# A MetaFormer layer on one core: each job of each engine gets its place in the step order from a table, in place of a first step and a pitch for each stage

## The chip, the cores and the metric

The kernel runs on one core of a Trainium2 chip. The metric is the time of one execution on the device, in microseconds, of which several runs give a median. TensorE is called PE below, VectorE DVE, ScalarE ACT, GpSimd POOL and SyncE SP.

## The reference, cut to what matters

For each of 32 images of 256 channels x 4096 tokens (float32):

```python
def conv(x, w1, b1, w2, b2):            # x normalised over its channels before
    pooled = x.mean(axis=(2, 3))
    h = relu(pooled @ w1.T + b1)
    delta = 2 * sigmoid(einsum('koh,bh->bko', w2, h) + b2[None]) - 1
    a, b = [1, 0] + delta[..., 0::2], [1, 0] + 0.5 * delta[..., 1::2]
    return max(x[:, None] * a[..., None, None] + b[..., None, None], axis=1)

def ffn(x, wr, br, w1, b1, w2, b2):     # x: tokens x channels, normalised over its channels
    weights = (einsum('bsd,do->bso', x, wr) + br)[..., 0]
    sel_idx = top_k(weights, 2048)[:, :2047]
    y = (gelu(sel @ w1 + b1) @ w2 + b2) * w_sel[..., None]   # sel = the chosen tokens
    return zeros.at[sel_idx].set(y) + x

x = x + conv(layernorm_channels(x), ...)
t = tokens(x)
t = t + ffn(layernorm(t), ...)
```

So half of the tokens of each image, those with the largest router weight, go through a 256 to 1024 to 256 network.

## The kernel before, in words

**Images and periods.** The work is software-pipelined over images. A period is 32 steps (`STEPS`), and in each step PE does one 128-row slice of the network for 512 chosen tokens: `first_product` (L608, 6 matmuls of 512 columns, float32 split into a high and a low part) for step s, and `second_product` (L620, 6 matmuls) for step s - 3 (`LAG`). Four blocks of 512 tokens times eight slices make the 32 steps. For each step ACT computes the GELU (`g`, L721) and its high part (`g_hi`, L727), and DVE the low part (`g_lo`, `low_half`, L979). `first_product(s)` waits for the GELU of step s - 2, `second_product(s)` for `g_lo(s)`, and the GELU of step s for `g_lo(s - 2)`. While image b is in its network, image b - 1 ends, and images b + 1, b + 2 and b + 3 go through their other stages, in the same 32 steps. This is what the offset of a job says (`FULL = (-1, 0, 1, 2, 3)`). Four periods of fewer offsets fill the pipeline (b = -3 to 0), 28 are full, and four drain it. One full period stands ahead of a loop of nine turns, each of three periods.

**The stages** are: LT (SP loads token rows into `T`), N1 and N1M (DVE: statistics and moments of the first normalisation), NORM (ACT normalises, L659; PE sums over tokens, L514), SUM and SE1 to SE4 (small: the squeeze network that gives the conv coefficients), LX (SP loads `X`), CV (PE transposes, ACT and DVE make the branches and add to `X`: L676, L874, L880), N2 (PE transposes `X` back, ACT copies to `T`, DVE takes the second statistics, L831; PE adds the router's product, L564), LF and N2M (last router line; moments, the router's keys), TK 0 to 7 (eight rounds in which DVE counts keys above 15 thresholds, L911 and L916, and PE sums the counts over partitions, L573, each round needing the one before), RANK1 and RANK2 (places of the chosen tokens), ZS (DVE for chunks 0 to 3, L849, ACT for 4 to 7, L708: the dense output rows), DO (SP stores them), SC (POOL scatters the rows to a table in HBM, 32 indirect transfers, L440), RL (SP loads chosen rows back, L414), XN (ACT normalises them, L686), XT (PE transposes, ACT and DVE split in high and low), YT (ACT takes the network's output from PSUM, L701; PE transposes; DVE adds it to `rows`, L962) and FS (POOL scatters to the output, 16 indirect transfers, L452). A stage's chunk or round is written with its number here (CV3, TK0).

**What orders the work.** `plan` gives each engine a list of jobs for each half step; that is the whole schedule, written out before the program is built. There are 64 slots in a period. A job at step -54 on PE stands at slot 10.0 of the period and belongs to the image two ahead. Each engine runs its list in order and waits on semaphores: an instruction that waits holds up all that stands behind it on its engine. On PE the order in step s is `first_product(s)`, the jobs of slot s.0, `second_product(s - 3)`, the jobs of slot s.5. On ACT it is GELU, slot s.0, `g_hi`, slot s.5; on DVE slot s.0, `low_half(s - 1)`, slot s.5. SP and POOL have nothing but the jobs, so only their order counts. Jobs of one slot stand in the order in which `plan` puts them in.

**PSUM banks.** XT, YT, N2, CV, NORM (two uses each), TK (one) and RANK1 (two) share three banks (`aux_ps`), which rotate in the order of PE's list (`bank_uses`, `bank_of`): a use waits until the third use before it has been read. So PE's order also sets which bank wait a job has.

**The lines that matter.** Before the change the places come from one first step and one pitch for each stage (`AT`, L29 to L31) and fixed distances between the engines of a stage (`plan`). For example the second statistics' moments, the dense rows and the first counting round:

```python
    for i in range(4):
        put("N2M", i, DVE=AT["N2M"] + 0.5 * i)      # slots 30.5, 31.0, 31.5 and 0.0 of the next period
    for r in range(8):
        t = AT["TK"] + AT["TKd"] * r
        put("TK", r, DVE=t, PE=t + 0.5)             # TK0: DVE 1.0, PE 1.5
```

ZS0 stands at slot 0.5 of DVE, ahead of TK0.

Of the kernel before, what the change touches and what calls it, by code (L numbers as in the profile page):

```python
# [6 lines left out]
ACT = mybir.ActivationFunctionType  # L7
# [9 lines left out]
LAG = 3  # L17
# [8 lines left out]
EPS_T = 1e-5  # L26


AT = dict(LT=-92.5, LTd=2, N1=-88, N1d=2, N1M=-72.5, NORM=-70.5, NORMd=1.5, SUM=-58, SE=-57.5,  # L29
          CV=-54, N2=-52.5, CVd=2.5, LX=-61, N2M=-33.5, TK=-31, TKd=1.4, ZS=-31.5, ZSd=1.5, RANK=-19.8,  # L30
          SC=-17.5, SCd=1.0)  # L31


def plan(chunks, fchunks, steps):

    slots = {e: [[] for _ in range(2 * steps)] for e in ("SP", "POOL", "PE", "ACT", "DVE")}

    def put(stage, k, **at):
        for engine, step in at.items():
            periods, slot = divmod(int(round(2 * step)), 2 * steps)  # L40
            slots[engine][slot].append((stage, -periods, k))

    hb = steps // fchunks
    for f in range(fchunks):
        t = hb * f
        put("RL", f, SP=t - 4 if f == 0 else t - 6)
        put("XN", f, ACT=t - 2.5)
        put("XT", f, PE=t - 1.5, ACT=t - 1.5, DVE=t - 1)
        put("YT", f, ACT=t + hb + LAG - 0.5, PE=t + hb + LAG + 0.5, DVE=t + hb + LAG + 1)
        put("FS", f, POOL=t + hb + LAG + 2)  # L50
    for k in range(chunks):
        t = AT["CV"] + AT["CVd"] * k
        put("LX", k, SP=AT["LX"] + AT["CVd"] * k)
        put("CV", k, PE=t, ACT=t, DVE=t + 0.5)
    for k in range(chunks):
        t = AT["N2"] + AT["CVd"] * k
        put("N2", k, PE=t, ACT=t, DVE=t + 0.5)
    put("LF", 0, PE=AT["N2"] + AT["CVd"] * chunks - 1)
    for i in range(4):
        put("N2M", i, DVE=AT["N2M"] + 0.5 * i)  # L60
    for r in range(8):
# [40 lines left out]
def metaformer_kernel(nc, x, x_tokens, conv_w1, conv_b1, conv_w2, conv_b2, router_w, router_b, ffn_w1, ffn_b1,  # L102
# [953 lines left out]
```

## Time and profile before

| | us |
|---|---|
| median of 3 runs (4459.35 to 4462.04) | 4460.35 |
| the profiled execution's own time | 4460.69 |
| its span, first to last instruction | 4458.6 |
| PE busy | 4096.6 |
| DVE busy | 3418.2 |
| ACT busy | 3226.9 |
| POOL busy | 1608.6 |

The profile is of one execution. What lies around the span is 2.1 us. PE's busy time counts each matmul to its modelled end, which lies behind the start of the next one, so PE can be busy without being at its peak; what tells of lost time are the waits, the distances between starts, and the granted clock. The trace's view of waits gives for each pair (who waited, for whom) the total, the number of times and the longest one. The 28 full periods and the one behind them lie between 357 and 4240 us.

### The profile page before, as it was taken

How to read it: one execution, taken by the hardware profiler on the slowest of the kernel's cores; microseconds unless marked ns; L12 is line 12 of the kernel's file. 1: busy time of each engine (PE TensorE's matmuls, PEld its weight loads, DVE VectorE, ACT ScalarE, POOL GpSimd, SP SyncE). 2: the span in 40 equal slices, each digit the busy share in tenths (PEclk: the TensorE clock that was granted, in tenths of full speed). 3: DMA queues.
4: the chain of work that ended last, by engine and by line, in shares of the span. 5: the costliest groups of instructions: out<-in, count | busy, mean ns of one | idle time of the engine just before them, and what ended most of it. 6: DMA issues, size and time to landing. Idle time of an engine off the chain costs nothing.

```text
span 4458.6 us, 87381 instructions
## 1 busy us (share of the span) xinstructions
PE 4096.6 (92%) x25924; PEld 3303.9 (74%) x25924; DVE 3418.2 (77%) x9262; ACT 3226.9 (72%) x5954; POOL 1608.6 (36%) x1541
## 2 busy tenths in 40 slices
PE   3599999999999999999999999999999999999989
PEld 2477777777777777777777777777777777777777
DVE  5787778788778787777787778777878887778653
ACT  3577777767777777777777777767777777777755
POOL 0233234443334442334433244433344432344441
PEclk8699999999999999999999999999999999999999
DMA  4444443344433444443444444444434444434320
GB/s 136 143 151 160 148 135 130 129 157 160 146 130 130 136 156 160 137 139 125 142 155 160 133 136 134 140 153 157 138 126 136 149 152 157 137 127 135 114 99 30
DMA packets 436244, 615.02 MB, mean 138 GB/s; under 512 B 42689, under 2 KB 314755, under 8 KB 435741
## 3 DMA queue, kind: packets, MB, share of 16 engines
q1 hardware_dynamic: 362012, 473.43, 33.0%
q0 software_dynamic: 73728, 135.56, 8.6%
q8 instruction: 233, 3.82, 0.4%
q14 instruction: 271, 2.21, 0.2%
HBM read 339.15 MB, written 337.64 MB: 152 GB/s over the span
## 4 chain that ended last, share of the span: by engine, by line
PE 61%; DVE 17%; ACT 11%; issue 8%; POOL 1%; DMA 1%; DVEq 1%; SPq 0%; ACTq 0%; POOLq 0%
PE psum L608 23%; PE psum L620 20%; PE psum L473 10%; PE psum L514 3%; ACT un L686 3%; PE psum L564 2%; ACT T L659 2%; DVE above L911 2%; ACT g L721 2%; DVE stats L824 2%; DVE rows L962 2%; DVE g_lo L979 1%; ACT g_hi L727 1%; POOL x_table L440 1%; DVE branch L874 1%
## 5 line engine op out<-in xcount | busy, mean ns | idle before, releaser
L452 POOL DMA_INDIRECT out<-rows x512 | 538.8, 1052 | 2211.0 <-DVE rows L962 2013.1
L440 POOL DMA_INDIRECT x_table<-T,index x1024 | 1068.7, 1044 | 635.8 <-issue 615.4
L721 ACT ACTIVATE g<-psum,fb 128x512 f32<-128x512 f32 x1024 | 701.4, 685 | 809.6 <-PE psum L608 659.0
L608 PE MATMUL psum<-xs_hi,w_hi 128*128 128x512 f32 x2048 | 862.5, 421 | 7.7 <-issue 4.8
L620 PE MATMUL psum<-g_hi,w_hi 128*128 128x512 f32 x2048 | 852.4, 416 | 0.1
L608 PE MATMUL psum<-xs_lo,w_hi 128*128 128x512 f32 x2048 | 813.2, 397 | 0.0
L620 PE MATMUL psum<-g_hi,w_lo 128*128 128x512 f32 x2048 | 813.1, 397 | 0.0
L620 PE MATMUL psum<-g_lo,w_hi 128*128 128x512 f32 x2048 | 812.3, 397 | 0.0
L608 PE MATMUL psum<-xs_hi,w_lo 128*128 128x512 f32 x2048 | 809.6, 395 | 0.0
L979 DVE TENSOR_TENSOR g_lo<-g,g_hi 128x512 fp32r<-128x512 f32 x1024 | 691.2, 682 | 115.3 <-ACT g_hi L727 62.3
L727 ACT CAST g_hi<-g 128x512 fp32r<-128x512 f32 x1024 | 635.8, 621 | 18.2
L831 DVE BATCH_NORM_STATS2 stats<-T 128x6 f32<-128x256 f32 x1024 | 361.1, 414 | 236.3 <-ACT T L650 234.4
L659 ACT ACTIVATE T<-T,offset,rstd 128x256 f32<-128x256 f32 x1024 | 529.6, 593 | 0.0
L874 DVE SCALAR_TENSOR_TENSOR branch<-psum,coef,branch 128x512 f32<-128x512 f32 x512 | 364.9, 748 | 172.5 <-ACT branch L676 171.0
L620 PEld LDWEIGHTS psum<-g_hi,w_hi 128*128 128x128 f32 x2048 | 392.9, 192 | 117.9 <-issue 37.4
L608 PEld LDWEIGHTS psum<-xs_hi,w_hi 128*128 128x128 f32 x2048 | 392.0, 191 | 103.0 <-issue 22.8
L620 PEld LDWEIGHTS psum<-g_hi,w_lo 128*128 128x128 f32 x2048 | 392.4, 192 | 88.8
L608 PEld LDWEIGHTS psum<-xs_lo,w_hi 128*128 128x128 f32 x2048 | 390.0, 190 | 88.4
L620 PEld LDWEIGHTS psum<-g_lo,w_hi 128*128 128x128 f32 x2048 | 393.8, 192 | 72.3
L608 PEld LDWEIGHTS psum<-xs_hi,w_lo 128*128 128x128 f32 x2048 | 390.5, 191 | 63.8
L676 ACT ACTIVATE branch<-psum,coef 128x512 f32<-128x512 f32 x512 | 373.6, 775 | 49.7 <-PE psum L473 48.8
L824 DVE BATCH_NORM_STATS2 stats<-T 128x6 f32<-128x256 f32 x1024 | 357.5, 412 | 12.9 <-DMA T<-x_tokens 10.5
(119 smaller groups left out, 5509.1 us busy)
## 6 DMA issues: line engine op xcount, KB each, us to landing
T<-x_tokens SPq DMA_DIRECT2D x256, 512.0 KB, 5.1
X<-x SPq DMA_DIRECT2D x256, 512.0 KB, 4.4
out<-T SPq DMA_DIRECT2D x256, 512.0 KB, 3.4
rows<-x_table SPq DMA_DIRECT2D x128, 520.0 KB, 4.3
x_table<-T,index POOLq DMA_INDIRECT x1024
out<-rows POOLq DMA_INDIRECT x512, 2.7
T<-ffn_w SPq DMA_DIRECT2D x2, 1024.0 KB, 6.5
cw<-conv_w SPq DMA_DIRECT2D x2, 128.0 KB, 2.2
```

The costliest lines, as they stand in the source:

```text
L440: pool.indirect_dma_start(x_table[q], IndirectOffsetOnAxis(ap=index[:, j:j + 1], axis=0), T[q][:, j, :], None, bounds_check=CHOSEN - 1, oo ...
L452: pool.indirect_dma_start(out, IndirectOffsetOnAxis(ap=row_id, axis=0), rows[k][:, i, 0:C], None, bounds_check=ROWS - 1, oob_is_err=False) ...
L473: return nc.tensor.matmul(out, src, ident[:], is_transpose=True, skip_group_check=True, **flags)
L608: m = nc.tensor.matmul(bank[:], w[:, half, h * P:(h + 1) * P], v[f % 2][:, half, :], start=(n == 0), stop=(n == 5))
L620: m = nc.tensor.matmul(y_ps[half][:], w[:, h, half * P:(half + 1) * P], v[:], start=(h == 0 and n == 0), stop=(h == HB - 1 and n == 2))
L659: a = nc.scalar.activation(row, row, ACT.Identity, bias=offset1[:, j:j + 1], scale=rstd[0][:, j:j + 1])
L676: nc.scalar.activation(branch[h][:], p.bank(job, h)[:], ACT.Identity, bias=coef[:, h, 3:4], scale=coef[:, h, 2:3]).then_inc(s_branch, 1)
L721: nc.scalar.activation(fresh[:], h_ps[s % 2][:], ACT.Gelu_apprx_tanh, bias=fb1[:, h:h + 1]).then_inc(s_g, 1)
L727: nc.scalar.copy(g_hi[s % HI_RING][:], fresh[:]).then_inc(s_ghi, 1)
L824: ins = nc.vector.bn_stats(stats[0][:, j, :], T[q][:, j, 0:C])
L874: nc.vector.scalar_tensor_tensor(branch[h][:], p.bank(job, h)[:], coef[:, h, 0:1], branch[h][:], ALU.mult, ALU.max).then_inc(s_max, 1)
L979: nc.vector.tensor_tensor(g_lo[place(q, s, LO_RING)][:], g[place(q, s, G_RING)][:], g_hi[s % HI_RING][:].bitcast(F32), ALU.subtract).then_ ...
```

## The change

`AT` becomes a table with one entry for each stage and engine, a tuple of steps by chunk, and `plan` only sorts the entries into the slots. No operation and no semaphore is changed, and each engine has the same jobs as before. What moves is the place of each job, and with PE's order the rotation of the banks. For ZS on ACT the tuple begins with chunk 4.

```diff
--- before.py
+++ after.py
@@ -26,64 +26,61 @@
 EPS_T = 1e-5
 
 
-AT = dict(LT=-92.5, LTd=2, N1=-88, N1d=2, N1M=-72.5, NORM=-70.5, NORMd=1.5, SUM=-58, SE=-57.5,
-          CV=-54, N2=-52.5, CVd=2.5, LX=-61, N2M=-33.5, TK=-31, TKd=1.4, ZS=-31.5, ZSd=1.5, RANK=-19.8,
-          SC=-17.5, SCd=1.0)
-
-
-def plan(chunks, fchunks, steps):
+
+AT = {
+    ("RL", "SP"): (-4, 2, 10, 18),
+    ("XN", "ACT"): (-3.5, 4, 12.5, 20.5),
+    ("XT", "PE"): (-2, 6.5, 14.5, 22),
+    ("XT", "ACT"): (-2, 6, 14.5, 21.5),
+    ("XT", "DVE"): (-1, 7, 14.5, 22.5),
+    ("YT", "ACT"): (10, 18, 26, 34),
+    ("YT", "PE"): (12, 20, 28, 36),
+    ("YT", "DVE"): (13, 20.5, 29, 37),
+    ("FS", "POOL"): (14, 19.5, 27, 30),
+    ("LX", "SP"): (-61, -58.5, -56, -53.5, -51, -48.5, -46, -43.5),
+    ("CV", "PE"): (-55, -51.5, -48.5, -48, -47, -43, -40, -38.5),
+    ("CV", "ACT"): (-54.5, -52, -48.5, -48.5, -47.5, -43.5, -40.5, -39),
+    ("CV", "DVE"): (-54, -51, -48, -48, -45.5, -42.5, -40, -37.5),
+    ("N2", "PE"): (-52.5, -50, -47.5, -45, -45, -39, -37, -35),
+    ("N2", "ACT"): (-52.5, -50, -48, -45.5, -45, -39.5, -37, -35.5),
+    ("N2", "DVE"): (-52, -49.5, -47, -45, -45, -39, -36, -35),
+    ("LF", "PE"): (-34.5,),
+    ("N2M", "DVE"): (-34.5, -32.5, -32.5, -32),
+    ("TK", "DVE"): (-32, -29.5, -28, -27, -27, -24.5, -22.5, -21),
+    ("TK", "PE"): (-29.5, -28.5, -27.5, -26.5, -25, -24, -21.5, -20.5),
+    ("RANK1", "DVE"): (-20.5,),
+    ("RANK1", "PE"): (-19,),
+    ("RANK2", "DVE"): (-18.5, -18),
+    ("ZS", "DVE"): (-30.5, -29, -26.5, -25.5),
+    ("DO", "SP"): (-25.5, -24, -22.5, -21, -19.5, -18, -16.5, -15),
+    ("SC", "POOL"): (-16.5, -16.5, -16.5, -16.5, -16, -14.5, -14.5, -14),
+    ("ZS", "ACT"): (-25.5, -21.5, -20.5, -19),
+    ("LT", "SP"): (-92.5, -90.5, -88.5, -86.5, -84.5, -82.5, -80.5, -78.5),
+    ("N1", "DVE"): (-88.5, -87, -82, -82, -79, -77, -76.5, -74.5),
+    ("N1M", "DVE"): (-73.5, -72),
+    ("NORM", "ACT"): (-70.5, -69, -67, -65.5, -65.5, -63.5, -60.5, -58.5),
+    ("NORM", "PE"): (-58.5,),
+    ("SUM", "DVE"): (-58.5,),
+    ("SUM", "PE"): (-58,),
+    ("SE1", "DVE"): (-57.5,),
+    ("SE1", "PE"): (-56,),
+    ("SE1", "ACT"): (-56.5,),
+    ("SE2", "DVE"): (-56.5,),
+    ("SE2", "PE"): (-55.5,),
+    ("SE3", "DVE"): (-55,),
+    ("SE3", "ACT"): (-56,),
+    ("SE4", "DVE"): (-55,),
+}
+
+
+def plan(chunks, steps):
 
     slots = {e: [[] for _ in range(2 * steps)] for e in ("SP", "POOL", "PE", "ACT", "DVE")}
-
-    def put(stage, k, **at):
-        for engine, step in at.items():
-            periods, slot = divmod(int(round(2 * step)), 2 * steps)
+    for (stage, engine), at in AT.items():
+        first = chunks // 2 if (stage, engine) == ("ZS", "ACT") else 0
+        for k, step in enumerate(at, first):
+            periods, slot = divmod(int(2 * step), 2 * steps)
             slots[engine][slot].append((stage, -periods, k))
-
-    hb = steps // fchunks
-    for f in range(fchunks):
-        t = hb * f
-        put("RL", f, SP=t - 4 if f == 0 else t - 6)
-        put("XN", f, ACT=t - 2.5)
-        put("XT", f, PE=t - 1.5, ACT=t - 1.5, DVE=t - 1)
-        put("YT", f, ACT=t + hb + LAG - 0.5, PE=t + hb + LAG + 0.5, DVE=t + hb + LAG + 1)
-        put("FS", f, POOL=t + hb + LAG + 2)
-    for k in range(chunks):
-        t = AT["CV"] + AT["CVd"] * k
-        put("LX", k, SP=AT["LX"] + AT["CVd"] * k)
-        put("CV", k, PE=t, ACT=t, DVE=t + 0.5)
-    for k in range(chunks):
-        t = AT["N2"] + AT["CVd"] * k
-        put("N2", k, PE=t, ACT=t, DVE=t + 0.5)
-    put("LF", 0, PE=AT["N2"] + AT["CVd"] * chunks - 1)
-    for i in range(4):
-        put("N2M", i, DVE=AT["N2M"] + 0.5 * i)
-    for r in range(8):
-        t = AT["TK"] + AT["TKd"] * r
-        put("TK", r, DVE=t, PE=t + 0.5)
-    put("RANK1", 0, DVE=AT["RANK"], PE=AT["RANK"] + 0.5)
-    for i in range(2):
-        put("RANK2", i, DVE=AT["RANK"] + 1 + 0.5 * i)
-    for k in range(chunks):
-        t = AT["ZS"] + AT["ZSd"] * k
-        put("ZS", k, **{"DVE" if k < chunks // 2 else "ACT": t})
-        put("DO", k, SP=t + 2)
-        put("SC", k, POOL=AT["SC"] + AT["SCd"] * k)
-    for k in range(chunks):
-        put("LT", k, SP=AT["LT"] + AT["LTd"] * k)
-        put("N1", k, DVE=AT["N1"] + AT["N1d"] * k)
-    for i in range(2):
-        put("N1M", i, DVE=AT["N1M"] + 0.5 * i)
-    for k in range(chunks):
-        t = AT["NORM"] + AT["NORMd"] * k
-        put("NORM", k, ACT=t)
-    put("NORM", 0, PE=AT["SUM"])
-    put("SUM", 0, DVE=AT["SUM"] + 0.5, PE=AT["SUM"] + 0.5)
-    t = AT["SE"]
-    put("SE1", 0, DVE=t, PE=t + 0.5, ACT=t + 0.5)
-    put("SE2", 0, DVE=t + 1, PE=t + 1.5)
-    put("SE3", 0, DVE=t + 2, ACT=t + 2)
-    put("SE4", 0, DVE=t + 2.5)
     return slots
 
 
@@ -121,7 +118,7 @@
     FULL = (-1, 0, 1, 2, 3)
     AHEAD = max(FULL)
     assert IMAGES > 2 * AHEAD
-    PLAN = plan(CHUNKS, FCHUNKS, STEPS)
+    PLAN = plan(CHUNKS, STEPS)
 
     xT = x.rearrange("b (h p) t -> b p h t", p=P)
     oT = out.rearrange("(b p j) c -> b p j c", p=P, j=BLOCKS)
```

Read as slots of a period (before, then after), the moves that change an order are these:

- **Around the period's end.** DVE: N2M0 30.5 to 29.5, N2M1 31.0 to 31.5, with XT0 (31.0) now ahead of it and N2M2 and N2M3 in place. TK0 1.0 to 0.0, now ahead of `low_half(31)` and of ZS0 (0.5 to 1.5). ZS1 2.0 to 3.0, ZS2 3.5 to 5.5, ZS3 5.0 to 6.5. YT3 4.0 to 5.0, and TK4 from 6.5 to 5.0, behind TK3. PE: XT0 30.5 to 30.0, LF 30.5 to 29.5, TK0 1.5 to 2.5, TK1 3.0 to 3.5. ACT: XN0 29.5 to 28.5, NORM4 31.5 to 30.5, YT3 2.5 to 2.0.
- **The squeeze network.** PE: NORM0 6.0 to 5.5, SUM from 6.5 (behind XT1) to 6.0 (ahead of it), SE1 7.0 to 8.0, SE2 8.0 to 8.5.
- **CV and N2 on PE.** Before: CV0 10.0, N20 11.5, CV1 12.5, N21 14.0, CV2 15.0, N22 16.5, CV3 17.5, N23 19.0, CV4 20.0, N24 21.5, CV5 22.5, N25 24.0, CV6 25.0, N26 26.5, CV7 27.5, N27 29.0. After: CV0 9.0, N20 11.5, CV1 12.5, N21 14.0, CV2 15.5, CV3 16.0, N22 16.5, CV4 17.0, N23 and N24 19.0, CV5 21.0, CV6 24.0, N25 25.0, CV7 25.5, N26 27.0, N27 29.0. ACT and DVE follow in the same order.
- **YT0 to YT3** half a step earlier on ACT, half a step later on PE, half a step or a whole one later on DVE. So YT0 on PE now stands behind N20, not ahead of it.
- **RANK1** on DVE 12.0 (behind N20) to 11.5 (ahead of it), on PE 12.5 to 13.0; RANK2 half a step later.
- **SP**: the eight stores DO 4 steps later, so LX0, LT0, LX1 and LT1 stand ahead of DO0. **POOL**: SC0 to SC7 closer together, SC7 now ahead of FS1 (before, behind it); FS3 stands in the image's own period; the order is the same otherwise.

## Rows read from the trace of the kernel before

**Rows 1.** The page, part 1: busy us (share of the span), instructions.

```profile
PE 4096.6 (92%) x25924; PEld 3303.9 (74%) x25924; DVE 3418.2 (77%) x9262; ACT 3226.9 (72%) x5954; POOL 1608.6 (36%) x1541
```

**Rows 2.** Waits of PE, 357 to 3978 us: us in total, times, longest us.

```profile
PE psum L573 <- DVE count L916: 111.2, 54, 5.7
PE psum L579 <- DVE branch L874: 32.1, 27, 1.2
PE psum L473 <- DVE rows L962: 19.5, 27, 0.7
PE psum L473 <- DVE xs_lo L969: 16.6, 27, 0.6
PE psum L473 <- DVE count L916: 8.3, 27, 0.3
PE psum L608 <- issue: 4.8, 8, 0.9
```

**Rows 3.** Timeline of PE at a period's end: start us, us, instruction, [idle before].

```profile
2236.28 0.39 PE L620 MATMUL psum<-g_lo,w_hi 128*128 128x512 f32 x1
2236.50 0.39 PE L620 MATMUL psum<-g_hi,w_lo 128*128 128x512 f32 x1
2240.00 0.18 PE L573 MATMUL psum<-count,ones_b 128*128 128x15 bf16 x1 [3.11 <-DVE count L916]
```

**Rows 4.** Timeline of DVE at the same end.

```profile
2229.74 1.29 DVE L969 TENSOR_TENSOR xs_lo<-psum,xs_hi 128x512 fp32r<-128x512 f32 x2 [2.45 <-ACT xs_hi L693]
...
2237.17 1.38 DVE L849 TENSOR_SCALAR T<-T,z_scale,z_offset 128x256 f32<-128x256 f32 x4
2238.46 0.71 DVE L911 SCALAR_TENSOR_TENSOR above<-digit_key,base,digits 128x480 bf16<-128x480 f32 x1
2239.21 0.66 DVE L916 TENSOR_REDUCE count<-above 128x15 bf16<-128x480 bf16 x1
```

**Rows 5.** Windows: length, busy us of PE, PEld, DVE, ACT, POOL; PEclk; DMA.

```profile
2240.00:2242.00 2.00, 2.00 (x7) 1.66 (x8) 2.00 (x6) 0.51 (x1) 0.00 (x0) 0.75 0.98 270
2242.00:2244.00 2.00, 2.00 (x6) 1.51 (x6) 1.90 (x6) 1.63 (x3) 0.00 (x0) 0.50 1.01 352
2244.00:2246.00 2.00, 2.00 (x11) 1.41 (x9) 1.34 (x4) 1.55 (x4) 0.00 (x0) 0.90 1.09 383
...
4111.00:4240.00 129.00, 123.12 (x806) 99.76 (x805) 93.06 (x239) 91.00 (x166) 49.63 (x48) 1.00 0.36 116
```

**Rows 6.** The same view, at the end of a loop's turn.

```profile
2100.00:2106.00 6.00, 0.57 (x3) 0.15 (x1) 4.85 (x18) 2.36 (x5) 0.00 (x0) 0.87 0.01 2
2106.00:2110.00 4.00, 3.71 (x10) 3.01 (x11) 3.90 (x12) 1.42 (x3) 0.00 (x0) 0.50 1.00 299
2110.00:2112.00 2.00, 2.00 (x8) 1.60 (x7) 0.66 (x2) 1.59 (x4) 0.00 (x0) 0.68 1.04 360
```

**Rows 7.** Line L800 (N2M3's first instruction): what its engine sat idle for before it.

```profile
  issue: 23.6, 8
```

**Rows 8.** Chain of waits, 2060 to 2080 us: start us, us, what.

```profile
2067.83 1.36 PE psum L608 x6
2069.20 0.87 PE psum L473 x8
```

**Rows 9.** Timeline of ACT: a NORM chunk, a CV chunk.

```profile
2231.34 2.08 ACT L659 ACTIVATE T<-T,offset,rstd 128x256 f32<-128x256 f32 x4
...
2275.14 1.43 ACT L676 ACTIVATE branch<-psum,coef 128x512 f32<-128x512 f32 x2
```

**Rows 10.** Waits of PE, 60 to 129 us (the second period).

```profile
PE psum L473 <- DVE X L880: 25.8, 8, 3.9
```

**Rows 11.** Timelines of PE and POOL behind the last full period.

```profile
4344.06 1.97 PE L473 MATMUL psum<-ident,un 128*128 128x128 f32 x8 [10.63 <-ACT un L686]
...
4325.42 0.97 POOL L452 DMA_INDIRECT out<-rows  x1 [2.12 <-issue]
```

**Rows 12.** Timeline of DVE: ZS3 beside POOL's FS3.

```profile
2253.73 1.56 DVE L849 TENSOR_SCALAR T<-T,z_scale,z_offset 128x256 f32<-128x256 f32 x4
```

## The prediction

> **What bounds the kernel now.** I read the page first. PE is busy for 92% of the span, DVE for 77%, ACT for 72% [rows 1]: PE is the bound, and what counts is whatever makes PE wait or slows it. The reader should see in PE's waits over the 27 full periods between 357 and 3978 us that the same five waits come back in each [rows 2]: 111.2 + 32.1 + 19.5 + 16.6 + 8.3 + 4.8 = 192.5 us, so 7.1 of a period's 3621 / 27 = 134.1 us. The largest is one place: TK0 on PE waits for DVE's count, 3.11 us in the period looked at closely [rows 3] and up to 5.7 [rows 2].
>
> DVE's timeline at that place shows why. XT0's low part could start only at 2229.7, behind 2.45 us of waiting for ACT; then come the rest of N2M, and ZS0 (1.38 us) stands ahead of the count (0.71 + 0.66) [rows 4], while PE has nothing but TK0 in front of it. The windows show what the stall costs on top: the granted clock is 0.75, 0.50 and 0.90 in three stretches of 2 us right behind it [rows 5], so 1.0 + 2.0 + 0.4 = 3.4 us at 1.2 GHz, worth 1.7 us of work.
>
> At the end of a loop's turn DVE idles 23.6 / 8 = 2.9 us more before N2M3 [rows 7]. There the stall is 5.7, and the low clock lasts 1.6 + 4.0 + 1.3 = 6.9 us [rows 6], of which the first 1.6 lie in the stall: 5.3 us of working PE lose 2.65. Over 27 periods, 8 of them such ends, the clock costs 19 x 1.7 + 8 x 2.65 = 53.5 us, 2.0 a period. Short gaps don't do that: the dip's 3.4 us all lie behind TK0, none behind RANK1's 1.2 us (the second row of [rows 2]), and from 4111 to 4240 us, a period with the same jobs on PE, PEclk is 1.00 throughout [rows 5].
>
> **What a period costs without waits.** Matmuls start 0.22 us apart but are drawn 0.39 long [rows 3], so each wait is some 0.17 longer than its idle time says; five and a bit a period make 0.9. 134.1 - 7.1 - 2.0 - 0.9 = 124.1 us is PE's own work, which the change leaves alone.
>
> **The change, part by part.** For each of PE's waits I asked when its data would be there in the new order, with durations from [rows 4, 8, 9]: six matmuls 1.36 us, a group of eight transposes 0.87, ACT's NORM chunk 2.0 and CV chunk 1.4.
>
> *The period's end.* Take 0 as the start of `first_product(31)`. PE then runs 28, 0, 29, 1, 30, 2, 31 in turn, 1.36 each: `second_product(31)` at 9.5, TK0 at 10.9 (it was at 8.2, ahead of `first_product(2)`). ACT has XN0 a step earlier, so xs_hi is there at -0.4 and DVE's XT0 ends at 0.5. DVE then has `g_lo(30)` 0.6, N2M1 1.4, N2M2 1.2, N2M3 2.2, TK0 1.4: the count is there at 7.3, 3.6 us early. `g_lo(31)`, now behind TK0, is there at 7.9, needed at 9.5. ACT's NORM3 and NORM4 back to back push GELU 31 to 4.8; `first_product(1)` needs it at 5.4. That is the tight place, 0.6 us of slack. So the stall goes, and its 1.7 us of clock with it. With the 2.9 us of a loop's end, `g_lo(31)` comes at 10.8: 1.3 us of stall stay there, and PE's own 0.6 (4.8 / 8) [rows 2]: 1.9 at 8 ends. A gap of that size had no clock dip (RANK1's, above).
>
> *RANK1* waited for DVE's CV1 (a bank). Now `first_product(13)` stands between: DVE reads the bank about 1.55 us after PE's first half of CV1, PE asks after 1.93. Gone by 0.4 us. *YT0 and N20* (0.7 + 0.3): with N20 ahead of YT0 on PE, the banks asked for are CV0's, long read. Gone. *XT3 then CV5* (0.6): XT3 now stands behind CV5 and 3 us of other work. Gone.
>
> *New ties.* NORM on PE and SUM: DVE has TK3, TK4 (2.6 us, ahead of `g_lo(4)` now), ZS2 and then SUM. SUM's second copy ends at 26.9, PE asks at 26.6: 0.3. TK3's count and PE's arrival coincide, 0.2 allowed. The second half of N21 asks for RANK1's bank as DVE frees it: 0.3 allowed. YT0 and CV1_1 come 0.5 us in time. With 0.17 for each of the two or three that show, 1.2 us a period. Below, these could be 0 (all ties fall well); above, each by one DVE job of 1.4 us, about 3.5.
>
> *CV2, CV3, N22, CV4, then N23 and N24 together.* ACT has CV3 ahead of GELU 16 and CV4 ahead of GELU 17. From the end of CV2 on PE: GELU 16 is there at 4.7, asked for at 9.4; GELU 17 at 9.8, asked for at 12.2; `g_lo(15)` (behind two CV jobs on DVE) at 6.8, asked for at 10.8; CV4's X at 13.8, N24 at 15.1. Nothing.
>
> *SP and POOL.* LX and LT loads go out ahead of the stores, none later than its use: the nearest is RL0, which waits for the last SC. Scatters start when RANK2 ends, half a step later, but FS1 is behind SC7 now, so the chain to XN0 gets shorter by FS1's four transfers (from [rows 11]: 2.12 of waiting and 4 x 1.3 = 5.2, so up to 7). In full periods XT0's wait for XN0 is not among PE's waits [rows 2]: the network's steps hide the chain; where they don't, behind the last full period, XT0 waits 10.63 us [rows 11].
>
> **The sum.** After: 124.1 + 1.2 + 8 x 1.9 / 27 = 125.9 a period, 8.2 less, x 27 = 221 us. The 28th full period, a plain one, gains 6.3 of waits (3.1 of them TK0's [rows 3]), 0.9 and 1.7, less 1.2: 7.7. The one behind it has PEclk 1.00 [rows 5], so gains no clock: 6.0. I give the one ahead of 357 us, whose first steps are light, 6.0 too. Behind them, of XT0's 10.63 us, the chain gets 6.7 shorter, but PE has `second_product(27)` (1.4) behind the stall instead of in it: 5.3. The filling periods: N2 waits eight times for its own CV's X, 25.8 us [rows 10], because CV and N2 alternate; with CV3 and CV4, CV5 and CV6 ahead of the N2 that follows them, DVE's work sets the pace, and I get about 38 us for chunks 2 to 7 where it was 48: 10 in the second period, 4 in the third, whose end hangs on the scatter chain (0 and 20 are the bounds for both). Together 221 + 7.7 + 6.0 + 6.0 + 5.3 + 14 = 260 us. 4460.7 - 260 = 4201; the median stands 0.3 below the profiled execution, so **4201**. By the waits' idle time alone, without the 0.9 a period, it would be 4226.
>
> **The rivals.** (1) *New waits take a good part back*: the ties above slip to 3.5 us a period and more, DVE being the engine with least to spare. 2.3 to 2.7 more over 30 periods, some 75 us: 4276. For it: TK4 and SUM stand close on DVE; against: each tie is at most one job long.
>
> (2) *POOL holds DVE*. ZS3 took 1.56 us where ZS0 took 1.38, with FS3's transfers beside it [rows 12, 4]. FS3 now falls on ZS2 and ZS3. If each is held for one POOL instruction, 0.97 us [rows 11], SUM is 1.9 us later: 31 x 1.9 = 59, so 4260. The traced hold is 0.18. The Trainium skill says, on the page "SBUF — State Buffer" (section "SBUF: two separate sides"), that GpSimd and VectorE share one pair of ports as an exclusive lock, so that the loser blocks for the whole instruction; by that rule this rival would be the forecast, and the row's 0.18 us speaks against it.
>
> (3) *Slower: ACT chained to PE at CV2 to N24.* ACT runs four jobs ahead of GELUs, each of which waits for PE. If PE comes to need GELU 16, 17 and 19 and the X of CV4 as it is made, each costs a round trip like the 3.2 us of the filling periods (25.8 / 8) [rows 10]: 4 x 3.2 = 12.8 us a period against 9 gained, net 3.8 x 30 = 114, 4575. It decides from about 9 us a period. The slacks of 1.3 to 4.7 us worked out above speak against it.
>
> (4) *Nothing changes*: only if the two tables gave the same lists. They don't (TK0, SUM and CV3 stand elsewhere), but PE's time could be set by something these rows hide: 4460.
>
> **How the numbers follow.** Forecast 0.81, (1) 0.12, (2) 0.03, (3) 0.03, (4) 0.01. Without new waits and with the fill at its best: 4201 - 30 x 1.2 = 4165, the low end; the high end takes in most of (1) and (2): 4275. A measurement of this kernel tells 0.2%, about 9 us, from no change. Faster 0.96, same 0.01, slower 0.03.
>
> **What would show it.** Right: TK0 on PE without a wait in full periods and 1 to 2 us at a loop's end; PEclk 1.00 from 357 to 4240 us; no wait for RANK1; a wait of PE for DVE's SUM below 1 us; periods of 125 to 126 us; 7 us or so left of the 10.6 before the last XT0. Wrong: a low clock still coming back each period, PE waiting for `g` or `g_lo` in steps 16 to 19, POOL's scatters ending later than XN0's turn, or waits of PE above 3 us a period.

## The result, and the profile after

| | before, us | after, us |
|---|---|---|
| median | 4460.1 | 4170.04 |
| lowest to highest of 4 runs | 4459.35 to 4462.04 | 4169.63 to 4171.34 |
| span of the profiled execution | 4458.6 | 4168.0 |

The ratio is 0.935, with a 95% interval of 0.9333 to 0.9366: 290 us faster. The forecast was 4201, with a range of 4165 to 4275: 31 us too slow, and the range holds the time.

The page of the kernel after, parts 1, 2 and 4 (the columns of part 1 are those of [rows 1]; PEclk is the granted clock in 40 slices of the span). Code lines are numbered 3 lower than before:

```profile
PE 3999.6 (96%) x25924; PEld 3249.2 (78%) x25924; DVE 3415.8 (82%) x9262; ACT 3214.0 (77%) x5954; POOL 1579.2 (38%) x1541
...
PEclk9699999999999999999999999999999999999999
...
PE 78%; DVE 8%; ACT 6%; issue 5%; POOL 1%; DMA 1%; SPq 0%; DVEq 0%; ACTq 0%; POOLq 0%
```

The same instructions ran, and DVE and ACT were as busy as before in microseconds [rows 1]. Only PE's own busy time fell, by 97 us. A matmul at half clock is drawn longer (0.63 us at 2242 us before, 0.39 at full clock), and so is the one ahead of a wait [rows 3]; both became fewer.

PE's waits over the 27 full periods, now 340 to 3706 us (in total, times, longest):

```profile
PE psum L617 <- DVE g_lo L976: 6.8, 8, 1.1
PE psum L570 <- DVE count L913: 3.7, 8, 0.5
PE psum L522 <- DVE sums L840: 3.4, 19, 0.2
PE psum L605 <- issue: 0.3, 1, 0.3
```

That is 14.2 us where it was 192.5 [rows 2]. The waits of RANK1 and of both kinds of transposes (YT0 with N20, and XT3) are gone from the list. Of the rest, what comes 8 times belongs to the loop's ends. The windows view of the same stretch, with the columns of [rows 5], shows no low clock:

```profile
340.00:3706.00 3366.00, 3343.23 (x21873) 2720.43 (x21872) 2871.37 (x7805) 2701.49 (x5024) 1330.18 (x1296) 1.00 0.47 154
```

**A plain period's end.** PE's timeline, the answer to [rows 3]: TK0 starts 0.23 us behind the last matmul of `second_product(31)`, with no wait. The clock stays full behind it.

```profile
2081.13 0.39 PE L605 MATMUL psum<-xs_hi,w_hi 128*128 128x512 f32 x1
...
2091.78 0.39 PE L617 MATMUL psum<-g_hi,w_lo 128*128 128x512 f32 x1
2092.01 0.18 PE L570 MATMUL psum<-count,ones_b 128*128 128x15 bf16 x1
```

DVE's timeline of the same place, the answer to [rows 4]. With 0 at 2081.13, where `first_product(31)` starts, XT0's low part ends at 0.8, the count at 7.6, the next two `g_lo` lie between 7.5 and 8.8, and ZS0 now stands behind them:

```profile
2080.62 1.28 DVE L966 TENSOR_TENSOR xs_lo<-psum,xs_hi 128x512 fp32r<-128x512 f32 x2
...
2087.31 0.72 DVE L908 SCALAR_TENSOR_TENSOR above<-digit_key,base,digits 128x480 bf16<-128x480 f32 x1
2088.06 0.66 DVE L913 TENSOR_REDUCE count<-above 128x15 bf16<-128x480 bf16 x1
2088.63 1.28 DVE L976 TENSOR_TENSOR g_lo<-g,g_hi 128x512 fp32r<-128x512 f32 x2
2089.83 1.38 DVE L846 TENSOR_SCALAR T<-T,z_scale,z_offset 128x256 f32<-128x256 f32 x4
```

**A loop's end.** PE's timeline there. DVE starts N2M3 3 us late, and PE waits for `g_lo(31)`; the sixth matmul of that product is followed by TK0 without a wait, and TK3 waits 0.42:

```profile
1964.70 0.39 PE L605 MATMUL psum<-xs_lo,w_hi 128*128 128x512 f32 x1
1965.90 0.50 PE L617 MATMUL psum<-g_hi,w_hi 128*128 128x512 f32 x1 [0.82 <-DVE g_lo L976]
1966.24 0.39 PE L617 MATMUL psum<-g_lo,w_hi 128*128 128x512 f32 x1
...
1967.40 0.18 PE L570 MATMUL psum<-count,ones_b 128*128 128x15 bf16 x1
...
1977.72 0.18 PE L570 MATMUL psum<-count,ones_b 128*128 128x15 bf16 x1 [0.42 <-DVE count L913]
```

**Period by period.** I take the start of N2M3 on DVE as a period's mark, since it comes once in each; a period is the distance between two. The 27 full periods took 3620.8 us before (357.5 to 3978.3) and 3366.0 after (340.2 to 3706.1):

| part | measured gain | forecast |
|---|---|---|
| first two filling periods | 10.6 | 10 |
| third filling period | 0.1 | 4 |
| the period ahead of the 27 | 6.6 | 6 |
| 27 full periods | 254.8 | 221 |
| 28th full period | 9.1 | 7.7 |
| the one behind it | 5.9 | 6 |
| the end | 3.4 | 5.3 |
| sum | 290.5 | 260 |

So all of the surplus is in the 27 full periods: the plain ones take 123.4 to 124.4 us, those with a loop's end 127.0, and the forecast's mean was 125.9.

### The profile page after: what moved, and what is told of

The parts are those of the page before. It is cut to its first block, busy times and chain, and to the rows that moved or that the text cites. A ratio compares the mean times of both kernels' runs of the same rounds, so it can differ in the third digit from the quotient of the medians.

```text
span 4168.0 us, 87396 instructions
## 1 busy us (share of the span) xinstructions
PE 3999.6 (96%) x25924; PEld 3249.2 (78%) x25924; DVE 3415.8 (82%) x9262; ACT 3214.0 (77%) x5954; POOL 1579.2 (38%) x1541
## 4 chain that ended last, share of the span: by engine, by line
PE 78%; DVE 8%; ACT 6%; issue 5%; POOL 1%; DMA 1%; SPq 0%; DVEq 0%; ACTq 0%; POOLq 0%
PE psum L617 30%; PE psum L605 28%; PE psum L470 14%; PE psum L561 3%; ACT T L656 2%; ACT branch L673 1%; POOL x_table L437 1%; DVE T L846 1%; DVE above L908 1%; DVE g_lo L976 1%; ACT g L718 1%; DVE branch L871 1%; PE psum L522 1%; DVE X L877 1%; ACT g_hi L724 1%
## 5 line engine op out<-in xcount | busy, mean ns | idle before, releaser
L449 POOL DMA_INDIRECT out<-rows x512 | 529.4, 1034 | 2030.3 <-DVE rows L959 1892.7
L437 POOL DMA_INDIRECT x_table<-T,index x1024 | 1048.7, 1024 | 555.1 <-issue 552.1
L605 PE MATMUL psum<-xs_hi,w_hi 128*128 128x512 f32 x2048 | 841.2, 411 | 5.9 <-DVE xs_lo L966 3.0
L605 PE MATMUL psum<-xs_lo,w_hi 128*128 128x512 f32 x2048 | 803.7, 392 | 0.0
L617 PE MATMUL psum<-g_hi,w_lo 128*128 128x512 f32 x2048 | 802.9, 392 | 0.0
L617 PE MATMUL psum<-g_lo,w_hi 128*128 128x512 f32 x2048 | 801.5, 391 | 0.0
L605 PE MATMUL psum<-xs_hi,w_lo 128*128 128x512 f32 x2048 | 800.4, 391 | 0.0
L617 PEld LDWEIGHTS psum<-g_hi,w_hi 128*128 128x128 f32 x2048 | 386.8, 189 | 98.4 <-issue 29.5
```

The costliest lines, as they stand in the source:

```text
L437: pool.indirect_dma_start(x_table[q], IndirectOffsetOnAxis(ap=index[:, j:j + 1], axis=0), T[q][:, j, :], None, bounds_check=CHOSEN - 1, oo ...
L449: pool.indirect_dma_start(out, IndirectOffsetOnAxis(ap=row_id, axis=0), rows[k][:, i, 0:C], None, bounds_check=ROWS - 1, oob_is_err=False) ...
L605: m = nc.tensor.matmul(bank[:], w[:, half, h * P:(h + 1) * P], v[f % 2][:, half, :], start=(n == 0), stop=(n == 5))
L617: m = nc.tensor.matmul(y_ps[half][:], w[:, h, half * P:(half + 1) * P], v[:], start=(h == 0 and n == 0), stop=(h == HB - 1 and n == 2))
```

## The experiments

Each "gain" or "loss" is a difference of medians. The experiments ran in three sets, each with the kernel before in it (4461.03, 4460.51 and 4461.71 us). The gains of e1 and e2 are against the first of these; every other gain or loss is against the kernel after's 4170.04, which comes from a set of its own. The kernel before differs by 1.6 us at most over the four.

### 1. One half of the change and the other

**e1_end_only** has the new places for N2M, TK and ZS on DVE, TK and LF on PE, XN0 and NORM on ACT, and XT0, and the old ones for all else. Against the kernel after, in part:

```diff
-    ("CV", "PE"): (-55, -51.5, -48.5, -48, -47, -43, -40, -38.5),
+    ("CV", "PE"): (-54, -51.5, -49, -46.5, -44, -41.5, -39, -36.5),
...
-    ("YT", "PE"): (12, 20, 28, 36),
+    ("YT", "PE"): (11.5, 19.5, 27.5, 35.5),
...
-    ("RANK1", "PE"): (-19,),
+    ("RANK1", "PE"): (-19.5,),
```

> The old places everywhere, but the new ones for the period's end alone: N2M, TK and ZS on DVE, TK on PE, XN0, XT0, LF and NORM on ACT. My theory (the waits at the period's end and the ones at RANK1, YT0/N20 and XT3 are independent, each paid on PE's own path): TK0's and TK2's waits and all low clock go, the waits of 1.2, 0.7, 0.3 and 0.6 us stay, 3.5 us a period above the new kernel with what each wait hides, and the filling and draining as before: 4270 to 4300 us, PEclk 1.00 in the full periods. Rival (DVE as a whole is late, and only all moves together make room): the TK0 wait stays above 1.5 us, 4340 us or more.

**e2_rest_only** is its complement, whole, against the kernel after:

```diff
-    ("XN", "ACT"): (-3.5, 4, 12.5, 20.5),
+    ("XN", "ACT"): (-2.5, 4, 12.5, 20.5),
-    ("XT", "PE"): (-2, 6.5, 14.5, 22),
+    ("XT", "PE"): (-1.5, 6.5, 14.5, 22),
-    ("XT", "ACT"): (-2, 6, 14.5, 21.5),
+    ("XT", "ACT"): (-1.5, 6, 14.5, 21.5),
-    ("LF", "PE"): (-34.5,),
-    ("N2M", "DVE"): (-34.5, -32.5, -32.5, -32),
-    ("TK", "DVE"): (-32, -29.5, -28, -27, -27, -24.5, -22.5, -21),
-    ("TK", "PE"): (-29.5, -28.5, -27.5, -26.5, -25, -24, -21.5, -20.5),
+    ("LF", "PE"): (-33.5,),
+    ("N2M", "DVE"): (-33.5, -33, -32.5, -32),
+    ("TK", "DVE"): (-31, -29.5, -28, -27, -25.5, -24, -22.5, -21),
+    ("TK", "PE"): (-30.5, -29, -27.5, -26.5, -25, -23.5, -22, -20.5),
-    ("ZS", "DVE"): (-30.5, -29, -26.5, -25.5),
+    ("ZS", "DVE"): (-31.5, -30, -28.5, -27),
-    ("NORM", "ACT"): (-70.5, -69, -67, -65.5, -65.5, -63.5, -60.5, -58.5),
+    ("NORM", "ACT"): (-70.5, -69, -67.5, -66, -64.5, -63, -61.5, -60),
```

> The complement: the new places, but the old ones for N2M, TK and ZS on DVE, TK on PE, XN0, XT0, LF and NORM on ACT. My theory: TK0's wait of about 3 us (5.5 at a loop's end) and TK2's 0.4 come back with the low clock, 5.5 us a period over the new kernel, RANK1, N20 and XT3 waits stay away, the second period keeps its 10 us: 4340 to 4370 us; together with the run of the period's end alone the gains add up to the whole 290 us within 30. Rival (one part makes room for the other): the two gains add to less than 230 us, that is this run stands near 4430.

Measured: e1 4303.0 (4302.61 to 4304.15), ratio 0.9646 (0.963 to 0.9662), a gain of 158 us, 3 us outside its range. e2 4402.0 (4400.01 to 4408.08), ratio 0.9867 (0.985 to 0.9883), a gain of 59, which misses its range by 32. PE's waits of e1, 360 to 3650 us:

```profile
PE psum L576 <- DVE branch L871: 31.0, 26, 1.2
PE psum L470 <- DVE rows L959: 18.8, 26, 0.7
PE psum L570 <- DVE count L913: 17.9, 26, 0.9
PE psum L470 <- DVE xs_lo L966: 15.4, 25, 0.6
PE psum L470 <- DVE count L913: 9.5, 26, 0.4
PE psum L617 <- DVE g_lo L976: 7.1, 8, 0.9
```

The rows of RANK1, YT0 and XT3 are those of [rows 2], untouched. The count's wait is down from 4.1 us a period to 0.7, and that 0.7 is TK2's (0.4 before): TK0 does not wait in any full period. PEclk is 1.00. And of e2, same stretch:

```profile
PE psum L570 <- DVE count L913: 110.2, 49, 5.7
PE psum L470 <- ACT un L683: 30.3, 24, 1.3
PE psum L605 <- DVE xs_lo L966: 22.3, 22, 1.7
```

Here TK0's wait stays whole (3.0 to 3.1 us in plain periods), and three waits appear that the kernel before does not have. TK5's is one, 0.94 us in each period, inside the count's row. The other two come from XT0: in a plain period XN0 ends 8.0 us ahead of N2M3's start, as in the kernel before, but PE asks for it 9.2 us ahead in e2 where it was 7.1 before. So PE comes to XT0 earlier than ACT has XN0 ready, and e2 gains less than its list of removed waits. The gains add up to 217, not to 290 within 30 as I expected: by the sum of the gains the rival's side (less than 230). Each half is worth more with the other in place.

### 2. What of the end's order mattered

All of these start from the kernel after, and their diffs are given by lines of e2's. **e5_count_order_old** puts DVE's order (N2M, TK, ZS) and TK on PE back, and leaves ACT, XT0 and LF new: it is the four `TK`, `N2M` and `ZS` lines of e2's diff.

> The new kernel with the old places for N2M, TK and ZS on DVE and TK on PE; XN0, XT0, LF and NORM on ACT stay new. The run with both groups old stood at 4402 us, with new waits of PE for XN0 (1.3 us) and XT0. My theory (two causes in series: ACT's XN0 a step too late holds XT0 and with it N2M; then ZS0 and g_lo(31) stand ahead of the count): with XN0 early the count is made about 2 us after the new kernel's, TK0's wait is 1.2 to 1.8 us in a plain period, too short for a low clock, the waits for XN0 and XT0 are gone: 4225 to 4260 us, low clock at loop ends at most. Rival (DVE's order alone makes the whole stall): the wait is near 3 us with its low clock, 4320 or more.

**e9_tk_zs_old** puts back the `TK` lines and `ZS` on DVE only:

> The new kernel with the old places for TK and ZS on DVE and TK on PE alone; N2M0 stays at 29.5. In the run with N2M old as well TK0's wait was 3.1 us, and DVE stood idle for 1.8 us waiting for g_hi ahead of N2M0. My theory now (the stall has two parts in series on DVE, N2M0 behind that wait, and ZS0 with g_lo(31) ahead of the count): the wait of TK0 falls to 1.2 to 1.8 us in plain periods, low clock at loop ends at most: 4235 to 4270 us. Rival (N2M's place is worth nothing): 3 us and its low clock stay, 4320 or more.

**e10_n2m_old** puts back `N2M` only:

> The new kernel with the old places for N2M alone (N2M0 at 30.5, N2M1 at 31.0). My theory: the count comes some 2 us later but still ahead of TK0 at slot 2.5; g_lo(31), behind it, comes about 1.2 us after PE asks for it, more at loop ends: second_product waits 0.8 to 1.5 us a period, no low clock, 4195 to 4230 us. Rival (all of it fits in the slack): 4168 to 4180.

**e11_act_old** puts back the `XN`, `XT`, `LF` and `NORM` lines of e2's diff:

> The new kernel with the old places for XN0 and NORM on ACT, XT0 on all, and LF; DVE's order at the period's end stays new. In the run with everything at the end old, PE waited 1.3 us for XN0 and 1 us or more for XT0's low part in most periods. My theory: these waits come from ACT, which has more work ahead of XN0 in the new CV and N2 order, and stand here alone: 2 to 2.5 us a period, no low clock but at loop ends, 4225 to 4255 us. Rival (they came from DVE's old order): no such waits, 4170 to 4185.

| put back | median | loss | |
|---|---|---|---|
| N2M on DVE (e10) | 4210.59 (4209.15 to 4211.63) | 41 | time as expected, clock not |
| TK, ZS (e9) | 4259.78 (4257.01 to 4261.03) | 90 | as expected |
| both (e5) | 4331.85 (4330.56 to 4336.07) | 162 | the rival's side |
| XN0, XT0, LF, NORM (e11) | 4324.49 (4324.25 to 4325.04) | 154 | much more than expected |
| all of these (e2) | 4402.0 | 232 | |
| the other stages (e1) | 4303.0 | 133 | |

In e5 PE's waits, 360 to 3650 us, are one line (and 0.4 us of issue), though XN0 and XT0 come early:

```profile
PE psum L570 <- DVE count L913: 121.0, 51, 6.0
```

The 51 are two in each period: TK0's, 3.0 to 3.1 us in plain periods and 5.5 to 6.0 at loop's ends, as before, and TK5's 0.94, which e2 and e9 have too. DVE's timeline of e5 says why TK0 waits. A `g_lo` that waits 1.80 us for ACT stands directly ahead of N2M0; the rest of N2M (with XT0 and a `g_lo` between), another `g_lo` and ZS0 follow, and only then the count:

```profile
2159.44 0.69 DVE L976 TENSOR_TENSOR g_lo<-g,g_hi 128x512 fp32r<-128x512 f32 x1 [1.80 <-ACT g_hi L724]
...
2169.12 0.69 DVE L976 TENSOR_TENSOR g_lo<-g,g_hi 128x512 fp32r<-128x512 f32 x1 [0.26 <-DVE digit_key L813]
2169.73 1.37 DVE L846 TENSOR_SCALAR T<-T,z_scale,z_offset 128x256 f32<-128x256 f32 x4
2171.02 0.71 DVE L908 SCALAR_TENSOR_TENSOR above<-digit_key,base,digits 128x480 bf16<-128x480 f32 x1
2171.77 0.66 DVE L913 TENSOR_REDUCE count<-above 128x15 bf16<-128x480 bf16 x1
```

In that end TK0 on PE waits 3.08 us, as before 3.11 [rows 3]. So the wait for XT0's high part of [rows 4] did not make the stall. In e9, with N2M0 a step earlier, TK0 waits 1.4 to 1.6 in nearly all plain periods and 3.6 to 4.1 at loop's ends. In e10, with the new TK and ZS, TK0 does not wait; TK3 waits up to 0.7 instead, and `g_lo(31)` makes PE wait 2.4 to 2.8 at each loop's end. The places of N2M, TK and ZS carry the stall, then, and ACT's do not.

Two things are mixed in here. TK5's wait, some 24 us between 360 and 3650 us, is part of the losses of e5 and e9 and has nothing to do with the period's end. And e5 and e9 put TK0 back on PE too, from slot 2.5 to 1.5; DVE's order with PE's old place, or the other way round, was not tried. An estimate from the timeline above: in the kernel after the count is there at 7.6, and the old place of TK0 comes at 8.2. So in plain periods DVE's new order is enough by itself; PE's later place makes room at the loop's ends, where the count comes 3 us later.

In e11 the count is in time, and PE waits elsewhere, 360 to 3650 us:

```profile
PE psum L470 <- ACT un L683: 31.7, 25, 1.3
PE psum L617 <- ACT un L698: 25.9, 21, 1.3
PE psum L617 <- DVE g_lo L976: 24.8, 24, 3.1
PE psum L605 <- DVE xs_lo L966: 22.2, 24, 1.5
PE psum L570 <- DVE count L913: 14.6, 25, 0.7
```

These are 119 us of its loss of 154, with a mean PEclk of 1.00. Lateness on ACT shows up at five places: XT0 waits for XN0, `first_product(0)` for XT0's low part, `second_product` for the bank that YT3's copy on ACT has not read yet, and so on. That one late job is passed on in this way fits the order of the waits but is not shown: which of the four moves carries it was not tried.

### 3. How long a wait costs the clock

The kernel after, with TK0 on PE at an earlier place, so that it waits for the same count. **e4_tk0_slot0** puts it at slot 0.0, **e6_tk0_slot05** at 0.5:

```diff
-    ("TK", "PE"): (-29.5, -28.5, -27.5, -26.5, -25, -24, -21.5, -20.5),
+    ("TK", "PE"): (-32, -28.5, -27.5, -26.5, -25, -24, -21.5, -20.5),
...
-    ("TK", "PE"): (-29.5, -28.5, -27.5, -26.5, -25, -24, -21.5, -20.5),
+    ("TK", "PE"): (-31.5, -28.5, -27.5, -26.5, -25, -24, -21.5, -20.5),
```

> The new kernel with one number changed: TK0 on PE at slot 0.0 instead of 2.5, DVE as it is. In the new kernel's trace the count is there 3.6 us after the end of the network slice ahead of slot 0.0. My theory: a wait of about 3.5 us returns in each period (6 at a loop's end), and with it 3.4 us or so of low clock a period, 1.7 us of work: 3.5 + 0.2 + 1.7 over some 30 periods and 8 x 3 more, 4330 to 4350 us. Rival (the low clock has another cause than this gap, or the wait only moves work that was slack before): PEclk stays 1.00 and the time is 4270 to 4300.

> The new kernel with TK0 on PE at slot 0.5 instead of 2.5: a wait of 2.2 us in a plain period (5.0 at a loop's end) where slot 0.0 gave 3.4. If such a gap brings no low clock: 21 x 2.4 + 9 x 4 = 86, 4256 us, and low clock only behind the 5 us gaps at loop ends, 10 to 25 us more: 4265 to 4280. If it does in each period: 4305 or more.

Measured: e4 4327.87 (4324.39 to 4328.22), a loss of 158 us, just under its range; e6 4247.18 (4246.06 to 4247.6), a loss of 77, below its range. PE's timeline of e4 at three ends in a row, the third a loop's:

```profile
1774.38 0.19 PE L570 MATMUL psum<-count,ones_b 128*128 128x15 bf16 x1 [3.48 <-DVE count L913]
...
1904.31 0.18 PE L570 MATMUL psum<-count,ones_b 128*128 128x15 bf16 x1 [3.42 <-DVE count L913]
...
2034.75 0.19 PE L570 MATMUL psum<-count,ones_b 128*128 128x15 bf16 x1 [6.24 <-DVE count L913]
```

and the 8 us behind each in the windows view:

```profile
1774.00:1782.00 8.00, 7.62 (x23) 6.09 (x24) 3.34 (x8) 2.62 (x5) 0.00 (x0) 0.63 0.17 57
1904.00:1912.00 8.00, 7.69 (x34) 6.39 (x35) 5.71 (x16) 4.41 (x8) 0.00 (x0) 1.00 0.34 95
2034.00:2042.00 8.00, 7.25 (x23) 5.83 (x24) 3.79 (x8) 2.35 (x5) 0.00 (x0) 0.67 0.12 41
```

Two waits that differ by 0.06 us: behind one PE ran at the lower of its levels (1.2 of 2.4 GHz) for most of the 8 us and did 23 instructions, behind the other at full clock, 34. Nor does a border lie between the two: another wait of 3.42, at 1511.6 us, lost the clock. At this length the wait alone does not tell whether the clock falls. In e6 the plain ends wait 2.1 us and keep the clock, and a loop's end with 4.12 loses it; first a plain one, then a loop's end, 8 us behind each:

```profile
1743.50:1751.50 8.00, 7.99 (x36) 6.63 (x37) 6.66 (x17) 5.60 (x10) 0.00 (x0) 1.00 0.57 180
...
1998.00:2006.00 8.00, 7.90 (x29) 6.36 (x30) 5.58 (x15) 4.01 (x7) 0.00 (x0) 0.79 0.56 171
```

What follows: with the count as early as in the kernel after, moving TK0 on PE from slot 2.5 to 0.0 costs 158 us. (Its place before the change was 1.5, which neither run has.) Over the 27 full periods e4 takes 3511.0 us, 145 more than the kernel after. PE's waits in them are 119.9 us where they were 14.2; the 19 more waits cost some 5 beyond their idle time (0.28 each, by section 5 below). That leaves some 34 us for the clock. The same estimate for the kernel before leaves 39 of its 254.8 (178.3 are waits, 134 fewer at 0.28 are 37.5), or 50 if set against e12, the version without waits; the prediction had 53.5.

### 4. The queues of SP and POOL

**e3_sp_pool_old**: DO, SC and FS at their old places.

```diff
-    ("FS", "POOL"): (14, 19.5, 27, 30),
+    ("FS", "POOL"): (13, 21, 29, 37),
-    ("DO", "SP"): (-25.5, -24, -22.5, -21, -19.5, -18, -16.5, -15),
-    ("SC", "POOL"): (-16.5, -16.5, -16.5, -16.5, -16, -14.5, -14.5, -14),
+    ("DO", "SP"): (-29.5, -28, -26.5, -25, -23.5, -22, -20.5, -19),
+    ("SC", "POOL"): (-17.5, -16.5, -15.5, -14.5, -13.5, -12.5, -11.5, -10.5),
```

> The new kernel with the old places for all of SP and POOL (the stores DO four steps earlier, FS1 ahead of SC7). My theory: in full periods nothing on PE waits for a transfer, so only the wait of the last XT0 for the scatter chain grows again, by 3 to 7 us: 4173 to 4178. Rival (stores and loads in the old order meet the scatters and delay X or T loads in every period): 1 us a period or more, 4200 or above.

Measured: 4176.21 (4175.15 to 4177.45), a loss of 6.2, as expected. The 27 full periods take 3367.4 us against 3366.0. The rest is one place, the last XT0. PE's waits behind the last full period, the kernel after first, then e3:

```profile
PE psum L470 <- ACT un L683: 5.6, 1, 5.6
```

```profile
PE psum L470 <- ACT un L683: 11.0, 1, 11.0
```

### 5. The loop's end, and a version with PE alone as the limit

**e7_nine_periods_a_turn** and **e8_no_loop** write 9 and 27 periods into a turn (in e7 `body` is `3 * TURN`, in e8, which has one turn left, as here):

```diff
+            body = 9 * TURN
...
-            with eng.Fori(0, (N_FULL - peeled) // TURN) as i:
-                for k in range(TURN):
-                    b = nc.snap(i * TURN + (b0 + k), engines=[eng.engine], min_val=b0 + k,
+            with eng.Fori(0, (N_FULL - peeled) // body) as i:
+                for k in range(body):
+                    b = nc.snap(i * body + (b0 + k), engines=[eng.engine], min_val=b0 + k,
```

> The new kernel with nine periods in a loop's turn in place of three, so 3 turns in place of 9. In the new kernel a period with a loop's end is 3.1 us longer than the others (126.9 against 123.5 and 123.8), of which PE's waits show 1.3. My theory: the end of the turn itself costs it: 6 ends fewer, 4149 to 4154 us. Rival (instructions that run the first time cost it, in a turn or out of it): no gain, 4165 to 4180.

> The same with all 27 periods in one turn, so no jump back. By the theory that the jump costs 3.1 us: 8 ends fewer, 4143 to 4148 us. Rival: as the new kernel, 4165 to 4180, or slower if longer code has a price of its own.

**e12_no_loop_sum_first** is e8 with ZS2 half a step later, behind SUM on DVE:

```diff
-    ("ZS", "DVE"): (-30.5, -29, -26.5, -25.5),
+    ("ZS", "DVE"): (-30.5, -29, -26, -25.5),
```

> The kernel without a jump back (4147 us), with ZS2 on DVE at slot 6.0 instead of 5.5, so SUM's copies stand ahead of it. The wait of PE for SUM, 0.18 us as idle time and 0.3 by the distance between starts, should go: 0.3 x 31 = 9 us, 4136 to 4142 us. Rival: DVE's later ZS2 pushes SE1 and XT1, and a wait of the same size stands there: 4146 to 4152.

Measured: e7 4158.52 (4157.56 to 4160.15), a gain of 11.5 where 16 to 21 were expected. e8 4147.42 (4147.24 to 4147.82), a gain of 22.6, as expected: 2.8 us for each of 8 ends. e12 4135.92 (4134.11 to 4136.42), ratio 0.9268 (0.9256 to 0.9281), as expected. e8's only wait of PE in 360 to 3650 us is the one for SUM (the code lines of e7, e8 and e12 are numbered 1 higher):

```profile
PE psum L523 <- DVE sums L841: 4.5, 27, 0.2
```

In e12 PE has no wait in that stretch at all, and every period takes 123.4 us; its windows row:

```profile
360.00:3650.00 3290.00, 3285.91 (x21626) 2686.69 (x21619) 2834.16 (x7704) 2658.86 (x4945) 1369.54 (x1287) 1.00 0.47 155
```

The 4.5 us of SUM's wait, 0.17 each time, are worth more than themselves, 11.5. The starts on PE show how. In e12 the first matmul of SUM starts 0.23 us behind the one ahead of it, and the second 0.02 behind the first; in e8 these are 0.55 and 0.13. So the wait moves PE by 0.32 + 0.11 = 0.43 us, and 27 x 0.43 = 11.6. Of the 0.32, half is not seen as idle, because the matmul ahead of a wait is drawn that much too long, as in [rows 3]; the 0.11 is a slower restart. Beyond its idle time a wait thus costs some 0.28 us. e7's two remaining ends cost 3.0 each, and most of its other periods took 123.8 to 124.3, where e8's took 123.7 to 123.9. Why these are longer stays open. e12 is the fastest version here, 34 us below the kernel after; its price is a longer program, as 27 periods stand in it one by one.

## Why the prediction was right, and where it was off

**The stall and its clock**, the largest term, went as forecast. The walk through the period's end gave 7.3 for the count and 10.9 for TK0, and the trace has 7.6 and 10.9. The end with a loop gave 1.3 us for `g_lo(31)`, and it took 0.82 idle, 1.0 by the distance of starts. GELU 31, the tight place, ends at 4.8 and `first_product(1)` starts at 5.4, both to 0.1 us as worked out. e4 shows what such a wait costs, with TK0 at another place.

**What the prediction said of its cause was half wrong.** It read [rows 4] as a chain: XT0's low part waits 2.45 us for ACT, "then come the rest of N2M". e5 has no such wait and the full stall. In e5 N2M0 is held by its place behind `low_half(29)`, whose own wait of 1.80 us for ACT comes up once the other is gone. The sum did not suffer, because the walk used the new order on all engines at once.

**ACT at the period's end.** The prediction had 0.6 us of slack there, between GELU 31 and `first_product(1)`. That slack held, and no run takes it away: in none of e11's rows does PE wait for ACT's `g`. What e11 shows is another place beside it, XN0 ahead of XT0, where 5.4 us a period go (123.8 to 129.2). I had expected 2 to 2.5 there: I counted XT0's wait, and not the waits that stand behind it in e11's list.

**Waits that were to go** for RANK1, YT0 and XT3 went; e1, which has the old places for them, keeps all three, each within 0.1 us of its size in [rows 2].

**PE's own work** was 124.1 by the forecast, and e12 measures 123.4, as it has no wait: 0.7 x 27 = 19 us. The term is the price of a wait beyond its idle time, for which the prediction had 0.9 a period: five and a bit waits at 0.17. [rows 2] has 170 waits in 27 periods, 6.3 each, since the count's are two a period; and each costs 0.28, with the slower restart of section 5. That makes 1.8 (an estimate), of which the clock, put a little too high at 53.5, takes back 0.1.

**New ties**, places where PE and the data come at about the same time, were 1.2 us a period; the plain periods of 123.8 less 123.4 leave 0.4: 0.8 x 27 = 22 us. SUM's tie was 0.2 of idle time where 0.3 was forecast; the one at TK3 shows only at loop's ends, and the one at N21 nowhere.

**The loop's end** was 1.9 and is 2.8: 8 x 0.9 = 7 us the other way. TK3's wait of 0.42, which [rows 7]'s 2.9 us of delay push over its edge, is one part that the sum had not. Together 19 + 22 - 7 = 34, the 254.8 less 221.

**The filling periods.** The second gained its 10, the third nothing. The two longest of PE's waits in the third, 118 to 218 us:

```profile
PE psum L570 <- DVE count L913: 18.9, 6, 8.2
PE psum L498 <- ACT lines L650: 17.1, 1, 17.1
```

The second row is one wait of 17 us: LF needs N27, whose copy on ACT stands behind XN0, and XN0 waits for rows from the table, as the timeline of ACT shows. In the kernel before XN0 waited for the same rows, 0.68 us. So the end of this wait is set by the scatter chain, and what PE wins ahead of it makes it only longer.

```profile
208.27 2.07 ACT L683 ACTIVATE un<-rows 128x256 f32<-128x256 f32 x4 [12.88 <-DMA rows<-x_table]
210.25 1.04 ACT L647 COPY T<-psum 128x512 f32<-128x512 f32 x2
```

**The end.** The last XT0's wait shrank from 10.63 [rows 11] to 5.6, by 5.0, not to the 7 I named. Of these 5.0 only 3.4 are left in the time, where 5.3 was forecast; the `second_product(27)` that now stands behind the wait (1.4) is the likely rest. e3 shows that the queues of SP and POOL did it; which of the moves in them was not tried apart.

**The rivals.** (1) New waits of 3.5 us a period: there are 14.2 us in 27 periods, so it fell. (2) POOL holding DVE: FS3's last transfer starts at 2104.59 and takes 0.97, and ZS2, from 2105.24, takes 1.41 where ZS3 without one takes 1.37. The line's own view gives the shortest, median and longest of its 512 instructions:

```profile
L846 DVE TENSOR_SCALAR T<-T,z_scale,z_offset x512: 394/405/446, 121.8 to 3976.7; 128x256 f32<-128x256 f32 x171
```

The longest is 52 ns over the shortest, far from the 0.97 us of a transfer. In the kernel before, where ZS3 took 1.56, the same line's longest is 609 over a median of 407: 0.2 us, so the hold that the prediction read there never came near a whole transfer either. The Trainium skill, on the page "SBUF — State Buffer" (section "SBUF: two separate sides"), says that whichever of the two engines starts first keeps the shared ports for its whole instruction, but binds this to VectorE instructions in a two-port mode or with two inputs in SBUF. The prediction left that condition out. No row tells the mode of these instructions, so the rule is neither confirmed nor refuted here; what is shown is that POOL's indirect transfers did not hold them for an instruction's length. (3) ACT chained to PE at CV2 to N24: no such wait is in the list. (4) fell with the result.

## What to carry to other kernels

Walk through the one tight place of the period on every engine with measured durations, and write down the slack of each job: here that gave the time of the count to 0.3 us and the tight place on ACT to 0.1. Gains of moves in an in-order schedule don't add up: put back one by one, three parts that make up this change cost 133, 154 and 162 us, 449 in all, for a whole of 290, while its two halves made alone brought only 217. And count a wait by the distance of starts, not by its idle time: 0.17 us idle a period was worth 0.4.

## What was not expected of the hardware

- **The same wait can lose the clock or keep it.** Waits of 2.2 us and less kept full clock in every plain period of e6. In e10 the waits at the loop's ends are 2.36 to 2.81: 2.36 and 2.54 kept it, and the six others lost it, one of them of 2.39. 3.42 did both in e4, and 3.1 lost it in the kernel before [rows 3, 5]. 3.6 to 4.5 us lost it at every loop's end of e6 and e9. So neither 2.5 nor 3.5 us of waiting decides it, and e10's expectation of no low clock was wrong. The windows rows above show what PE did behind some of them.
- **The loop's end makes DVE idle 3 us whatever the order**, 23.6 us in 8 ends before and after, and it is gone with the loop. The line's view of N2M3's first instruction (L797) in the kernel after gives it word for word as [rows 7] does for L800.
